# Repeated waits stood once per engine, and one output projection laid in four column groups, in a gated cross-attention block

**Profiler page.** How to read it: one execution, slowest core, us unless ns; L and a number is a source line. 1 busy time by engine, 2 the same in 40 slices (tenths; PEclk the granted TensorE clock), 3 DMA queues, 4 the chain that set the end, 5 groups by cost and what they waited for, 6 DMA issues and landing times.

```text
span 64.8 us, 1727 instructions; the slowest of 8 cores (63.7 to 64.8 us)
## 1 busy us (share of the span) xinstructions
PE 57.6 (89%) x573; PEld 41.2 (64%) x573; DVE 46.7 (72%) x215; ACT 30.3 (47%) x78; POOL 32.4 (50%) x72
## 2 busy tenths in 40 slices
PE   4994869999999997999999989999979999999900
PEld 1320748668787864857675757667638989789700
DVE  0163587499989988896898352569899995999350
ACT  5400026654611919695793977940272404529200
POOL 5945003207950003884968499998503063395330
PEclk9999999999999999999999999999999999999999
DMA  0794979940000000000000000000000000000413
GB/s 0 217 255 143 302 253 307 295 175 0 5 0 13 0 1 1 1 4 11 6 8 6 12 2 0 0 10 0 0 0 0 0 0 0 0 0 0 159 42 123
DMA packets 2696, 3.81 MB, mean 59 GB/s; under 512 B 320, under 2 KB 1408, under 8 KB 2688
## 3 DMA queue, kind: packets, MB, share of 16 engines
q1 hardware_dynamic: 2688, 3.71, 19.2%
HBM read 3.15 MB, written 0.52 MB: 57 GB/s over the span
## 4 chain that ended last, share of the span: by engine, by line
PE 73%; DMA 8%; DVE 7%; ACT 4%; issue 2%; SPq 1%; DVEq 0%
PE ps L255 22%; PE ps L268 13%; PE ps L228 12%; PE ps L317 9%; DMA wk_and_cols<-wk_cols 8%; PE ps L279 6%; PE ps L358 6%; ACT probs L602 3%; DVE masked L769 2%; DVE xn L790 2%; PE ps L304 1%; PE ps L248 1%; PE ps L336 1%; PE ps L329 1%; DVE inv_sum L783 1%
## 5 line engine op out<-in xcount | busy, mean ns | idle before, releaser
L769 DVE CUSTOM_DVE_ANT_0 masked<-ps,mask 128x192 bf16<-128x192 f32 x64 | 18.6, 353 | 2.6 <-PE ps L268 2.6
L602 ACT ACTIVATE probs<-ps 128x384 f32<-128x384 f32 x32 | 13.4, 495 | 5.4 <-PE ps L279 5.3
L957 POOL TENSOR_SCALAR_AFFINE_SELECT probs<-probs 128x256 f32<-128x256 f32 (+1 forms) x16 | 8.4, 525 | 10.0 <-ACT probs L602 9.8
L268 PE MATMUL ps<-kz,qz 32*128 32x192 f32 x128 | 10.6, 344 | 0.6 <-ACT neg_max L597 0.5
L279 PE MATMUL ps<-qz,kz 32*128 32x192 f32 x128 | 10.5, 345 | 0.2
L268 PEld LDWEIGHTS ps<-kz,qz 32*128 32x128 f32 x128 | 7.7, 184 | 3.2 <-issue 2.0
L279 PEld LDWEIGHTS ps<-qz,kz 32*128 32x128 f32 x128 | 7.6, 184 | 1.2 <-issue 0.8
L960 POOL TENSOR_SCALAR_AFFINE_SELECT probs<-probs 128x512 f32<-128x512 f32 (+1 forms) x16 | 8.4, 524 | 0.0
L317 PE MATMUL ps<-probs,v_aug 128*32 128x192 f32 x128 | 6.4, 330 | 0.0
L967 POOL TENSOR_SCALAR var<-mv 128x1 f32<-128x1 f32 (+1 forms) x6 | 1.5, 249 | 8.3 <-DVE mv L738 8.2
L379 PE MATMUL ps<-const-bfloat16-1.0 128*128 128x512 bf16 x13 | 4.6, 518 | 1.0 <-PEq L1096 0.8
(11 more groups left out here) (74 smaller groups left out, 96.6 us busy)
## 6 DMA issues: line engine op xcount, KB each, us to landing
x_in<-x SPq DMA_DIRECT2D x2, 256.0 KB, 4.1
ctx_in<-ctx_t SPq DMA_DIRECT2D x2, 256.0 KB, 4.6
out<-result SPq DMA_DIRECT2D x4, 128.0 KB, 1.7
rows<-rows_in SPq DMA_DIRECT2D x1, 257.0 KB, 7.2
weight_v<-w_v SPq DMA_DIRECT2D x1, 256.0 KB, 6.0
weight_o<-w_o SPq DMA_DIRECT2D x1, 256.0 KB, 6.3
weight_kf<-w_kf SPq DMA_DIRECT2D x1, 256.0 KB, 7.2
weight_r<-w_r SPq DMA_DIRECT2D x1, 256.0 KB, 7.3
```

Source lines behind the costliest of these rows:

```text
L268: last = nc.tensor.matmul(bank[SCORE_BANK[n][c][i]][:, e * BAND:(e + 1) * BAND], qz[b][r:r + LANE, e, f, c * P:(c + 1) * P], kz[b][r:r + L ...
L602: nc.scalar.activation(probs[C * n + c][:, BH * i:BH * (i + 1), :].rearrange("p e q -> p (e q)"), bank[SHIFT_BANK[n][c][i]][:, 0:BH * BAND ...
L769: last = nc.vector.tensor_tensor_reduce(out=masked[C * n + c][:, BH * i + e, :], in0=bank[SCORE_BANK[n][c][i]][:, e * BAND:(e + 1) * BAND] ...
L957: nc.gpsimd.affine_select(out=tile[:, :, 0:first], in_=tile[:, :, 0:first], compare_op=ALU.is_ge, fill=fill, base=HALF if c == 0 else 0, p ...
```

**Timings so far.**

| | us |
|---|---|
| median of 3 runs | 66.87 (66.84 to 68.11) |
| profiled execution, its own time | 66.9 |
| its span on the slowest core | 64.8 (cores 63.7 to 64.8) |
| PE busy | 57.6 (89%), 573 matmul instructions |
| PE weight loads busy | 41.2 (64%) |
| VectorE busy | 46.7 (72%) |
| ScalarE busy | 30.3 (47%) |
| GpSimd busy | 32.4 (50%) |
| chain that ended last | PE 73%, DMA 8%, DVE 7%, ACT 4%, issue 2% |

**Reference program.**

```python
q, k, v = heads(layernorm(x) @ Wq.T + bq), heads(ctx @ Wk.T + bk), heads(ctx @ Wv.T + bv)
scores = einsum('bhqd,bhkd->bhqk', q, k) / sqrt(16)
attn = softmax(where(abs(i - j) <= 64, scores, -inf))
x = x + tanh(g_xattn) * (einsum('bhqk,bhkd->bhqd', attn, v) @ Wo.T + bo)
y = layernorm(x); y_prev = y shifted by one token
r = sigmoid((mu_r * y + (1 - mu_r) * y_prev) @ W_r.T)
kf = (mu_k * y + (1 - mu_k) * y_prev) @ W_k.T
out = x + tanh(g_ffn) * r * (square(relu(kf)) @ W_v.T)
```

**Modification.** Two things are changed. Waits that a helper repeated at each call now stand at the first call of that engine only: on TensorE for the weight and context loads, for the transposed normalised inputs and for the transposed attention result; on ScalarE and VectorE for the column biases; on VectorE also for the mask, the loaded rows and the added bias; on GpSimd for the halved gate. And the two chunks of the output projection of batch 0 are computed, instead of with one 128 x 128 stationary tile per feature chunk, with four stationary tiles of 32 columns, each in its column group and each with the whole 256-column moving side: 16 matmuls of the program in place of 4. The output projection of batch 1 and all other projections keep their form.

```diff
             def keys(b, o):
-                pe.wait_ge(wk_loaded[o], 16)
-                pe.wait_ge(ctx_loaded[b], 16)
+                if b == 0:
+                    pe.wait_ge(wk_loaded[o], 16)
+                if o == 0:
+                    pe.wait_ge(ctx_loaded[b], 16)
                 to_features(K_BANK[b][o], wk_halves[o], ctx_in[b], k_ready[b])
 
             def queries(b, o):
-                pe.wait_ge(wq_loaded[o], 16)
-                for f in range(FC):
-                    pe.wait_ge(xnt_done[b][f], 1)
+                if b == 0:
+                    pe.wait_ge(wq_loaded[o], 16)
+                if o == 0:
+                    for f in range(FC):
+                        pe.wait_ge(xnt_done[b][f], 1)
                 to_features(Q_BANK[b][o], wq_halves[o], xnt[b], q_ready[b])
...
-            def chunk_to_tokens(n, weight, src, c, ready):
+            def whole(to, stationary, moving, f):
+                return nc.tensor.matmul(to, stationary, moving, start=(f == 0), stop=(f == FC - 1))
+
+            def by_columns(to, stationary, moving, f):
+
+                for j in range(0, P, PAD):
+                    last = nc.tensor.matmul(to[j:j + PAD], stationary[:, j:j + PAD], moving, start=(f == 0),
+                                            stop=(f == FC - 1), tile_position=(0, j), skip_group_check=True)
+                return last
+
+            def chunk_to_tokens(n, weight, src, c, ready, form=whole):
                 for f in range(FC):
-                    last = nc.tensor.matmul(bank[n][:, 0:D], src[:, f, c * P:(c + 1) * P], w[weight][:, f, :],
-                                            start=(f == 0), stop=(f == FC - 1))
+                    last = form(bank[n][:, 0:D], src[:, f, c * P:(c + 1) * P], w[weight][:, f, :], f)
                 last.then_inc(ready, 1)
...
-            def project_out(b, c):
-                pe.wait_ge(w_loaded["o"], 16)
-                for f in range(FC):
-                    pe.wait_ge(att_done[b][f], 1)
-                chunk_to_tokens(O_BANK[b][c], "o", att[b], c, o_ready[b])
+            def project_out(b, c, form=whole):
+                if (b, c) == (0, 0):
+                    pe.wait_ge(w_loaded["o"], 16)
+                if c == 0:
+                    for f in range(FC):
+                        pe.wait_ge(att_done[b][f], 1)
+                chunk_to_tokens(O_BANK[b][c], "o", att[b], c, o_ready[b], form)
...
             def ffn_gate(b, c):
-                pe.wait_ge(w_loaded["r"], 16)
+                if (b, c) == (0, 0):
+                    pe.wait_ge(w_loaded["r"], 16)
                 pe.wait_ge(mix_r_done[b], c + 1)
                 chunk_to_tokens(GATE_BANK[b][c], "r", mix_r[b], c, r_ready[b])
...
-            project_out(0, 0)
-            project_out(0, 1)
+            project_out(0, 0, by_columns)
+            project_out(0, 1, by_columns)
...
             def maxima(n, c, i):
 
-                dve.wait_ge(mask_done, 3)
+                if (n, c, i) == MAX_ORDER[0]:
+                    dve.wait_ge(mask_done, 3)
                 dve.wait_ge(scores_ready[lane(n, i)], turn(SCORE_ORDER, n, c))
```

More of the change, by code:

```diff
@@ L251, in x_transposed @@
                             last.then_inc(xt_ready[b], 1)
-            def chunk_to_tokens(n, weight, src, c, ready):
+            def whole(to, stationary, moving, f):
[6 more added lines that the diff above has]
+            def chunk_to_tokens(n, weight, src, c, ready, form=whole):
                 for f in range(FC):
-                    last = nc.tensor.matmul(bank[n][:, 0:D], src[:, f, c * P:(c + 1) * P], w[weight][:, f, :],
-                                            start=(f == 0), stop=(f == FC - 1))
+                    last = form(bank[n][:, 0:D], src[:, f, c * P:(c + 1) * P], w[weight][:, f, :], f)
                 last.then_inc(ready, 1)
             def values(b, c):
-                pe.wait_ge(w_loaded["v"], 16)
-                pe.wait_ge(ctx_loaded[b], 16)
+                if (b, c) == (0, 0):
+                    pe.wait_ge(w_loaded["v"], 16)
                 chunk_to_tokens(V_BANK[b][c], "v", ctx_in[b], c, v_ready[b])
@@ L353, in ffn_keys @@
             def ffn_keys(b, c):
-                pe.wait_ge(w_loaded["kf"], 16)
+                if (b, c) == (0, 0):
+                    pe.wait_ge(w_loaded["kf"], 16)
                 pe.wait_ge(mix_k_done[b], c + 1)
@@ L369, in ffn_values @@
             def ffn_values(b, c):
-                pe.wait_ge(w_loaded["vf"], 16)
+                if (b, c) == (0, 0):
+                    pe.wait_ge(w_loaded["vf"], 16)
                 pe.wait_ge(sq_done[b], c + 1)
@@ L573, in keys_out @@
             def keys_out(b, o):
-                act.wait_ge(col_bias_done, 4)
                 act.wait_ge(k_ready[b], o + 1)
@@ L633, in _ @@
             x_transposed_out(0, 0)
+            act.wait_ge(col_bias_done, 4)
             queries_out(0, 0)
@@ L712, in keys_out @@
             def keys_out(b, o):
-                dve.wait_ge(col_bias_done, 4)
                 dve.wait_ge(k_ready[b], o + 1)
@@ L757, in values_out @@
             def values_out(b, c):
-                dve.wait_ge(rows_loaded, 16)
+                if (b, c) == (0, 0):
+                    dve.wait_ge(rows_loaded, 16)
                 dve.wait_ge(v_ready[b], c + 1)
@@ L800, in residual @@
                 dve.wait_ge(o_ready[b], c + 1)
-                dve.wait_ge(bias_added, b + 1)
+                if c == 0:
+                    dve.wait_ge(bias_added, b + 1)
                 nc.vector.scalar_tensor_tensor(out=x2[b][:, c, :], in0=bank[O_BANK[b][c]][:, 0:D], scalar=gate[:, 0:1],
@@ L865, in _ @@
             x_transposed_out(0, 1)
+            dve.wait_ge(col_bias_done, 4)
             keys_out(0, 0)
@@ L1003, in gate_of @@
             def gate_of(b, c):
-                pool.wait_ge(half_gate_done, 1)
+                if (b, c) == (0, 0):
+                    pool.wait_ge(half_gate_done, 1)
                 pool.wait_ge(tanh_done[b], c + 1)
```

**Estimate beforehand.** TensorE was taken to hold the chain of waits from 38.6 us to the end. 66.87 us less 0.1 us for column groups and 0.1 us for waits gave 66.7 us, range 66.3 to 67.1 us.

**Effect.** Run time went down by 0.7%.

| | before | after |
|---|---|---|
| median | 66.59 us (14 runs) | 66.14 us (14 runs) |
| ratio | | 0.993, 95% interval 0.9903 to 0.9956 |
| spans of the cores in the profiled execution | 63.7 to 64.8 us | 63.5 to 64.0 us |
| PE | 573 matmul instructions, 57.6 us busy | 597, 57.9 us busy |
| instructions of the page | 1727 | 1717 |

The kernel became 0.45 us (0.7%) faster. The interval of the ratio stands for a gain of 0.29 to 0.65 us. Forecast were 66.7 us in a range from 66.3 us; over 14 runs before took 66.59 us, not the 66.87 us of the first three runs that the sum started from.

A forecast was written before the change was run, and what follows sets the result against it.

The forecast's parts named there:

- The 31 mask waits taken from VectorE save nothing: VectorE's row maxima: they follow each other every 0.27 us, also across the repeated mask wait, so removing 31 waits saves nothing.
- The switches between whole array and column groups are worth 0.1 us: Either side of batch 0's projection: switches fall away, 0.1 us of the 0.14 us by which 1.92 us exceeds eight steps.
- The pace of the column form: Batch 0's projection, 32 instructions: 1.86 to 2.1 us, or about 1.7 us with a fixed cost per instruction.
- the term of the column form: Batch 0's projection in column groups, switches included: -0.2 to +0.1 us, likeliest -0.1.
- scaling by columns: Batch 0's projection: 4/3 of the sums over keys' cost per instruction, 0.058 to 0.066 us, if cost goes with columns.
- The feared case: Batch 0's projection: instructions queue on one column group, 0.1 us each, 3.2 us in all, time 68.1 us; slower given 0.03.
- The waits of TensorE: TensorE's blocks with repeated waits: at most 0.02 us gained for each of some 15 calls on the chain.
- The base: Time of the kernel before from which the forecast sum started: 66.87 us.
- TensorE holds the chain of waits almost without a break from 38.6 us to the end: Around the change and to the end: what TensorE's blocks cost there counts in full.

**Why the prediction was wrong.**

It got the direction, the small size of the effect, and the unmoved end stage right; it gave 66.7 us where 66.14 us came. It counted 0.1 us for each half of the change. The gain was 0.45 us in runs, and 0.59 us in TensorE's stretch from its first query projection to its last block of ffn values (50.93 to 50.34 us). It has two causes of equal size, each measured alone: with the column form of the projection and no wait removed the stretch was 50.63 us; with the waits removed and the projection as it was, 50.64 us. Both halves had been sized too small.

**"The 31 mask waits taken from VectorE save nothing" is the step that failed first.** It was read from maxima that follow each other without idle time. (The two rows read for it lie within one call, with no wait between them; but the maximum ahead of them, of the call before, started 0.28 us earlier as well, so the reading holds.)

```profile
27.83 0.35 DVE L769 CUSTOM_DVE_ANT_0 masked<-ps,mask 128x192 bf16<-128x192 f32 x1
```

That part was right: the step stayed 0.28 us after the change. But in six places of the kernel before, VectorE stands idle until scores arrive, and there the place of the wait counts. Two waits were written per call of two maxima, the mask first, so the mask wait, met long since, was on the computing instruction and the scores wait on a separate one ahead of it. From the start of a block of scores to its first maximum took 1.03 us; with the mask wait gone, so that the scores wait stands on the maximum itself, 0.92 us. The very first maximum keeps its mask wait and gained nothing; at the other five places VectorE started 0.10 to 0.11 us sooner. Of that, 0.11, 0.11 and 0.08 us reached TensorE's stretch in three stages, 0.29 us in all, as the first stage grew by 0.01 us. That it is the place and not the number of the waits was shown with all waits kept and only the two turned round: the stretch fell from 50.93 to 50.51 us, 0.13 us further than by removing them, and the kernel from 66.67 to 66.2 us. The further 0.13 us come from the very first maximum, whose pair is turned round there too: with the removed waits of the change and only that one pair turned round the stretch was 50.52 us.

The Trainium skill, "Perfetto Trace Analysis", section "Per-engine timelines", draws the same difference: an instruction that only the sequencer handles holds the sequencer while it waits, and the next one is decoded only then, while an instruction of VectorE is decoded and put into a wait queue first. The traces agree with it: 0.10 us from the separate wait (32.45 us) to the maximum (32.55 us), and 0.11 us saved without it.

**"The switches between whole array and column groups are worth 0.1 us" was the second term that was mis-sized.** They were worth 0.30 us: 0.11 us ahead of the projection and 0.20 us inside and behind it. The estimate took 0.1 us of the 0.14 us by which the projection's 1.92 us exceed eight steps of 0.222 us, and so could not see what the switch cost ahead of the projection, in the sums over keys, behind which the weight loads stood idle for 0.30 us. The step of 0.222 us also hid a part: twelve whole-array instructions in a row held 2.59 us, 0.216 us each, and from eight of those 1.92 us is 0.19 us away. With one of the two chunks in column form the number of switches stays the same and nothing was gained (50.95 us against 50.93). With the projection of batch 1 in column form too, where the neighbours are whole-array, the kernel lost 0.50 us in its last part (11.09 to 11.59 us). So the column form as such gives nothing; giving a block the form of both its neighbours does.

By the Trainium skill, "TensorEngine Tiling (Array Packing)", section "Key Properties", a change of tiling mode, not merely of tile, drains TensorE. The traces agree: weight loads stood idle 0.30 and 0.33 us at the two changes of form, and 0.17 us and not at all where the form stayed.

**The pace of the column form** had been given as 1.7 us or 1.86 to 2.1 us for 32 instructions, which made the term of the column form -0.2 to +0.1 us. Even its low end is only the 1.7 us in place of 1.92 us, with nothing for the sums over keys ahead. The pace was 1.72 us, 0.054 us each: a quarter of the whole-array step of 0.216 us, so four times the instructions cost the same. The sums over keys need 0.044 to 0.049 us for 192 columns, more than 3/4 of 0.054 us, so the cost does not go with the columns alone, and scaling by columns was the wrong one of the two. The feared case, two instructions of one f32 matmul queueing on their column group at 0.1 us each, did not come about.

**The waits of TensorE** were given up to 0.02 us for each of 15 calls, 0.1 us in all. They gave nothing that shows: from the projection of batch 1 to the last block of ffn values, where some ten of these calls stand, TensorE took 11.09 us before and after, and two kernels, one with all these waits removed and one with none, both with the scores wait on every first maximum, stand at 50.52 and 50.51 us in the stretch. What a whole wait instruction of TensorE costs is not shown by that, since most of the removed waits shared one with a wait that stays: 33 waits went, but only 13 wait instructions. The total of 0.1 us for waits had the wrong engine and a third of the size.

**The base** was 66.87 us from three runs; fourteen runs gave 66.59 us. From there the same sum would have said 66.4 us, which still misses the size; but the same range would have begun at 66.0 us and held 66.14 us. So that the time came out below the range is owed to the base as much as to the two terms.

**"TensorE holds the chain of waits almost without a break from 38.6 us to the end"** held for what it was used for, as all of the projection's 0.3 us arrived. But VectorE and ScalarE hold the chain for most of 46.15 to 48.61 us, and the 0.28 us for which VectorE stood idle ahead of that were about all the room there was: after the change a path through ScalarE and GpSimd ends last at that place.

**What to carry to other kernels.**

Where an engine waits for two semaphores, look in the built program for the one that stands on the compute instruction, and let that be the wait that is met last; price it at the places where that engine idles, not where it has a backlog. This was shown for VectorE; no run turned such a pair round on another engine. Give a short TensorE block the tiling of its neighbours, and count the changes of form on the path rather than its instructions: here a pair of them cost 0.3 us. When a stage is timed from start to start, look at the idle weight loads on both sides of it, since a switch is also paid in the stage ahead. And when a block on the path has become shorter, see how long the engine behind it had been idle for it (here 0.28 us): an estimate from this trace is that a still shorter projection would bring next to nothing.

**What was not expected of the hardware.**

On VectorE a wait that was met long ago costs 0.11 us at a start out of idle time when it is the one on the computing instruction and the wait for the scores stands on a separate one (1.03 against 0.92 us from the block of scores to the maximum), and nothing that shows when the two are turned round. And 32 f32 instructions on 32-column tiles with 256 moving columns run in 1.72 us, the time of 8 whole-array instructions without their borders.
